# Attention's normalization: the root of the variance taken as exponential of half the logarithm

## Chip, cores and metric

One core of one Trainium2 chip. The metric is the time of one execution on the device, in microseconds (us); of several executions the median.

## What is computed

A graph of 4096 nodes with 128 features and one dense 4096 x 4096 adjacency matrix `adj` goes through four layers. Behind each the input is added and every row is normalized: `(x - mean) / sqrt(var + 1e-5)`.

- Layer 0: `adj @ x`, a message step and a GRU cell.
- Layer 1: hyperbolic maps (norms, tanh, arctanh) around another `adj @ ...`.
- Layer 2, attention: `s = x @ H_v`; `softmax` over `adj * s` where `adj != 0`; the weights times `x`. Its normalization is what the change touches.
- Layer 3: five MLP rounds (of `v` and `u` in turn), each an `adj @ ...` and three 128 x 128 layers with leaky ReLU. The last round's normalization gives the output.

## The kernel before, in words

The nodes are cut into eight blocks of 512 columns, a block into four tiles of 128 nodes (`QT = 4`), and a block's rows of `adj` into eight chunks of 1 MB (`CHUNKS`) in a ring of eight buffers, which SyncE refills as soon as TensorE has used one (`adj_used`). The order on every engine is written out by hand: each engine has a function for a stage and waits on semaphores that count instructions done. On ScalarE a wait is carried by the instruction that follows it.

**Attention.** Block `b` has four rows (`k` = 0 to 3), each of 128 nodes by 4096. VectorE makes a row's masked logits and their maximum (`logits`: two instructions of 128x4096, L1166 and L1445, and `minus_max`, L1169). ScalarE takes the exponential in two halves (`exponentials`, L908). TensorE turns the row in eight groups (`turn`, L675) into PSUM; ScalarE copies each group to SBUF (L937); TensorE multiplies it with the node values (`aggregate_group`, L469). ScalarE's `attn` writes the order down: behind each of a row's eight copies stands what else is due. Behind group 1 and group 5 it is a half of the next row's exponential; behind groups 3 and 7 half of the mask of a row three rows ahead (`mask_half`, L919; three of four rows, the fourth is made by VectorE); behind `(k, g) = ATTN_SQRT = (1, 1)` the root; behind `ATTN_HI = (2, 7)` the rounded copy of the result (`round_attn`, L927).

**Attention's normalization.** `attn_norm(b - 1)` runs on VectorE behind the logits of row 2 of block `b`: it scales and adds the input, takes mean and variance, and, for the last block of a group, writes `var + eps` of the group's tiles to `s_in`. The groups are `NORM_PAIRS = ((0, 1), (2, 3), (4, 5), (6,), (7,))`. ScalarE's `small` (L756) takes the root of `s_in` into `s_out`; VectorE's `attn_norm_end` waits for it behind the logits of row 3, takes the reciprocal (L1482) and scales the rows (L1169). So groups that end with blocks 1, 3, 5 and 6 have their root in blocks 2, 4, 6 and 7. Block 7's falls into the first block of MLP round 0 (`tail`): the root behind chunk 2 on ScalarE, `attn_norm` and `attn_norm_end` behind chunks 1 and 2 on VectorE.

**MLP rounds.** Each chunk is split in two: ScalarE rounds it (`round_chunk`, L1008), VectorE subtracts that from the chunk (`subtract_chunk`, L1166), TensorE does three matmuls for each of the chunk's four tiles. The layers of the block before stand between chunks (`stages`). Block 0 of each round is written out, blocks 1 to 7 are a loop of the program (`Fori`). In the last round the output's normalization comes with it: on VectorE `final_ask` behind chunk 4 and `final_end` behind chunk 6, on ScalarE `final_root` (again `small`, L756) behind chunk 5. So within the loop ScalarE does chunks 0 to 5 of block `b`, the root of block `b - 1`, then chunks 6 and 7 and, in the next pass, chunk 0.

**Activation tables.** ScalarE reads a function from a table set. The program's build places an `ACT_TABLE_LOAD` ahead of an activation where it is needed; it shows in the trace under the line of that activation. Two activations exist to bring a load forward: L1109 (root) and L1116 (exponential, ahead of attention's first).

Of the kernel before, what the change touches and what calls it, by code (L numbers as in the profile page):

```python
# [24 lines left out]
ALU = mybir.AluOpType  # L25
ACT = mybir.ActivationFunctionType
# [6 lines left out]
BLOCKS = N // BW  # L33
QT = BW // P
# [8 lines left out]
GRU, HYPER, ATTN, MLP0, ROUNDS = 0, 1, 2, 3, 5  # L43
# [14 lines left out]
NORM_PAIRS = ((0, 1), (2, 3), (4, 5), (6,), (7,))  # L58
# [73 lines left out]
class Steps:  # L132
# [13 lines left out]
    def then(self, instruction):  # L146
        self.count(instruction)
        self.wait()
# [6 lines left out]
def small_before(layer, b):  # L155

    return {ATTN: 0, PASSES - 1: len(NORM_PAIRS)}[layer] + b
# [12 lines left out]
def norm_pair(b):  # L170

    return next(i for i, pair in enumerate(NORM_PAIRS) if b in pair)


def whole(p, c):
    return c in WHOLE_CHUNKS.get(p, ())
# [67 lines left out]
def build(nc, adj, adj_rows, x_feats, weights, columns, rows, out):  # L244
    with ExitStack() as ctx:
        def sb(name, *shape):
            return ctx.enter_context(nc.sbuf_tensor(name, [P, *shape], FP32))

        def sem(name):
            return ctx.enter_context(nc.semaphore(name))  # L250
# [49 lines left out]
        ident = sb("ident", P)  # L300
# [19 lines left out]
        mv = sb("mv", 3 * QT, 2)  # L320
        mask_bias, warm = sb("mask_bias", 1), sb("warm", 2)
        s_in = sb("s_in", 2 * QT)
        s_out = sb("s_out", 2 * QT)
        sc = sb("sc", 6, QT)

        acc = ctx.enter_context(nc.psum_tensor("acc", [P, 2, BW], FP32))
# [21 lines left out]
        bot_copied, mixed_ready = sem("bot_copied"), sem("mixed_ready")  # L348
        squares_ready = sem("squares_ready")
        hyper_asked, hyper_done = sem("hyper_asked"), sem("hyper_done")  # L350
        small_asked, small_done = sem("small_asked"), sem("small_done")
        nodes_ready = sem("nodes_ready")
        hidden_lin, hidden_ready = sem("hidden_lin"), sem("hidden_ready")
# [395 lines left out]
        def _(act):  # L749
# [3 lines left out]
            def small(n, func):  # L753

                act.wait_ge(small_asked, n)
                nc.scalar.activation(s_out[:, :], s_in[:, :], func).then_inc(small_done, 1)  # L756

            def message(c):

                act.wait_ge(x_made, c + 1)  # L760
                made = e[c % len(e)].rearrange("p (q f) -> p q f", q=QT)
                if whole(GRU, c):
                    nc.scalar.activation(x_raw[:, c, :, :], made, ACT.Copy).then_inc(x_raw_ready, 1)
                else:
                    nc.scalar.activation(x_hi[:, c, :, :], made, ACT.Copy).then_inc(x_hi_ready, 1)
# [137 lines left out]
            def exponentials(b, k, h):  # L903

                b, k = (b + 1, 0) if k == QT else (b, k)
                act.wait_ge(logits_ready, b * QT + (k + 1))
                half = ring[:, 2 * k + h, :, :].rearrange("p q w -> p (q w)")
                nc.scalar.activation(half, half, ACT.Exp, bias=minus_max[:, b % 2, k:k + 1],  # L908
                                     accum_out=half_sum[:, b % 2, h, k:k + 1])\
                    .then_inc(probs_ready, 1)  # L910

            def mask_half(n, h):

                b, k = n // QT, n % QT
                act.wait_ge(adj_loaded[2 * k + h], b * 16 + (ATTN * BLOCKS + 1) * 16)
                if n > 1:
                    act.wait_ge(logits_ready, n - 1)
                half = ring[:, 2 * k + h, :, :].rearrange("p q w -> p (q w)")
                nc.scalar.activation(mask[n % 2][:, h * HALF_ROW:(h + 1) * HALF_ROW],  # L919
                                     half.bitcast(UINT32), ACT.Relu, bias=mask_bias[:, 0:1],  # L920
                                     scale=-BIT_STEP).then_inc(mask_made, 1)

            def round_attn(b):

                act.wait_ge(norm_ready, b + 1)
                tiles = slice(b * QT, (b + 1) * QT)
                nc.scalar.activation(split[0][0][:, tiles, :], x_attn[:, tiles, :],  # L927
                                     ACT.Copy).then_inc(attn_hi_ready, 1)

            def attn(b):  # L930

                done = NORM_PAIRS[norm_pair(b - 1)] if b else ()
                ends = b and done[-1] == b - 1
                for k in range(QT):
                    for g in range(GROUPS):
                        act.wait_ge(probs_turned, (b * QT + k) * GROUPS + (g + 1))
                        nc.scalar.activation(turned[g % TURN_BUFS][:, :], e[g % TURN_BUFS][:, :],  # L937
                                             ACT.Copy).then_inc(turn_copied, 1)

                        n = b * QT + k  # L940
                        if g in (1, 5) and n + 1 < BLOCKS * QT:
                            exponentials(b, k + 1, g // (GROUPS // 2))
                        ahead = n + MASK_LEAD
                        if g in (3, 7) and ahead < BLOCKS * QT and ahead % QT in ACT_MASKED:
                            mask_half(ahead, g // (GROUPS // 2))
                        if (k, g) == ATTN_SQRT and ends:
                            small(small_before(ATTN, norm_pair(b - 1)) + 1, ACT.Sqrt)
                        if (k, g) == ATTN_HI and ends:
                            for d in done:
                                round_attn(d)  # L950
# [60 lines left out]
            def round_hi(p, b, after):  # L1011

                for c in range(CHUNKS):
                    if not whole(p, c):
                        round_chunk(p, b, c)
                    after(c)

            def stages(r, b):

                def after(c):  # L1020
                    if HIDDEN_AT <= c < HIDDEN_AT + 4 + (r == 0):
                        mlp(r, b, c - HIDDEN_AT)
                    if r == ROUNDS - 1 and c == LAST_SQRT_AT:
                        final_root(b)

                return after

            for c in range(4):
                message(c)
            for c in (2, 3):  # L1030
                round_chunk(GRU, 0, c)
            for c in range(4, CHUNKS):
                message(c)
# [79 lines left out]
                score_copy(s)  # L1113
            for h in range(2):
                mask_half(1, h)
            nc.scalar.activation(warm[:, 1:2], ident[:, 0:1], ACT.Exp)  # L1116
            for h in range(2):
                exponentials(0, 0, h)
            for h in range(2):
# [1 line left out]
            for b in range(BLOCKS):  # L1121
                attn(b)

            act.wait_ge(adj_used, MLP0 * BLOCKS * CHUNKS)
            for r in range(ROUNDS):
                p = MLP0 + r
                if r == 0:
                    def tail(c):
                        if c == TAIL_SQRT:
                            small(small_before(ATTN, norm_pair(BLOCKS - 1)) + 1, ACT.Sqrt)  # L1130
                        if c == TAIL_HI:
                            round_attn(BLOCKS - 1)

                    round_hi(p, 0, tail)
                else:
                    round_hi(p, 0, stages(r - 1, BLOCKS - 1))
                with act.Fori(1, BLOCKS) as b:
                    round_hi(p, b, stages(r, b - 1))
# [5 lines left out]
        def _(dve):  # L1144
            v = nc.vector
            steps = Steps(dve, dve_steps)
            then = steps.then
# [5 lines left out]
            def at(buffer, b):  # L1153
                return buffer[:, bass.ds(b * QT, QT), :]
# [10 lines left out]
            def tt(o, a, b, op):  # L1165
                return v.tensor_tensor(o, a, b, op)  # L1166

            def ts(o, a, s1, s2, op0, op1=None):
                return v.tensor_scalar(o, a, s1, s2, op0, *([op1] if op1 is not None else []))  # L1169
# [308 lines left out]
            def attn_norm_end(pair):  # L1478

                n = len(pair) * QT  # L1480
                dve.wait_ge(small_done, small_before(ATTN, norm_pair(pair[0])) + 1)
                then(v.reciprocal(s_out[:, 0:n], s_out[:, 0:n]))  # L1482
                for i, b in enumerate(pair):
                    mixed = at(x_attn, b)
                    for q in range(QT):
                        m = i * QT + q
                        last = ts(mixed[:, q, :], mixed[:, q, :], mv[:, m, 0:1], s_out[:, m:m + 1],
                                  ALU.subtract, ALU.mult)
                    last.then_inc(norm_ready, 1)
# [231 lines left out]
```

## Time and profile before

| | |
|---|---|
| median of three runs | 1967.74 us (1967.29, 1967.74, 1971.96) |
| the profiled execution | 1966.16 us, its span 1964.4 us |
| TensorE busy | 1851.9 us (94%) |
| VectorE busy | 1551.2 us (79%) |
| ScalarE busy | 1372.9 us (70%) |
| mean granted clock of TensorE | 0.977 of full speed |

Busy shares are means over stages with different limits, so what a change in one stage is worth is read from that stage: the chain of work that ended last, cut to a stretch, tells which engine the end waits for there, and a timeline of one engine tells what stands between two of its instructions. In a timeline a mark in brackets is the time that the engine sat idle ahead of the instruction, and what it waited for; no mark means no wait worth telling. Starts and durations overlap a little, since the next instruction starts while the last elements of the one before are written.

### The profile page before, as it was taken

How to read it: one execution, taken by the hardware profiler on the slowest of the kernel's cores; microseconds unless marked ns; L12 is line 12 of the kernel's file. 1: busy time of each engine (PE TensorE's matmuls, PEld its weight loads, DVE VectorE, ACT ScalarE, POOL GpSimd, SP SyncE). 2: the span in 40 equal slices, each digit the busy share in tenths (PEclk: the TensorE clock that was granted, in tenths of full speed). 3: DMA queues.
4: the chain of work that ended last, by engine and by line, in shares of the span. 5: the costliest groups of instructions: out<-in, count | busy, mean ns of one | idle time of the engine just before them, and what ended most of it. 6: DMA issues, size and time to landing. Idle time of an engine off the chain costs nothing.

```text
span 1964.4 us, 25945 instructions
## 1 busy us (share of the span) xinstructions
PE 1851.9 (94%) x9176; PEld 1461.8 (74%) x9176; DVE 1551.2 (79%) x1819; ACT 1372.9 (70%) x1399; POOL 0.9 (0%) x8
## 2 busy tenths in 40 slices
PE   8998989989639999999999999999999999999997
PEld 5665654656439999998777778888777788887775
DVE  5667765475788989898588788888888888889997
ACT  4666654446479999999677767777777777776664
POOL 0000000000000000000000000000000000000000
PEclk9999999999859999999999999999999999999999
DMA  9776657878505555555688889999999999989993
GB/s 390 288 269 246 249 193 276 302 266 314 188 19 185 183 174 185 176 173 172 245 326 325 325 333 334 345 343 343 338 336 340 342 342 342 343 342 349 347 347 129
DMA packets 75957, 543.35 MB, mean 277 GB/s; under 512 B 8560, under 2 KB 8688, under 8 KB 10224
## 3 DMA queue, kind: packets, MB, share of 16 engines
q1 hardware_dynamic: 75888, 542.42, 74.7%
q8 instruction: 44, 0.72, 0.1%
q14 instruction: 25, 0.20, 0.0%
HBM read 540.29 MB, written 2.10 MB: 276 GB/s over the span
## 4 chain that ended last, share of the span: by engine, by line
PE 66%; ACT 16%; DVE 11%; issue 5%; DMA 1%; DVEq 0%; ACTq 0%; SPq 0%
PE acc L469 55%; PE epi L469 8%; ACT ring L908 4%; ACT work L937 4%; DVE adj_lo L1166 3%; ACT mask L919 3%; PE epi L675 2%; ACT adj_hi L1008 2%; DMA ring<-in_adj 1%; DVE t L1166 1%; DVE x_gru L1172 1%; DVE fac L1166 1%; DVE t L1172 1%; ACT t L810 1%; DVE x_gru L1169 1%
## 5 line engine op out<-in xcount | busy, mean ns | idle before, releaser
L1166 DVE TENSOR_TENSOR adj_lo<-ring,adj_hi 128x2048 fp32r<-128x2048 f32 x382 | 869.5, 2291 | 229.8 <-ACT adj_hi L1008 229.3
L1008 ACT ACTIVATE adj_hi<-ring 128x2048 fp32r<-128x2048 f32 x382 | 728.2, 1912 | 147.5 <-PE acc L469 132.7
L469 PE MATMUL acc<-adj_hi,value_hi 128*128 128x512 f32 x1280 | 536.1, 419 | 4.8 <-DVE adj_lo L1166 4.8
L469 PE MATMUL acc<-adj_hi,value_lo 128*128 128x512 f32 x1280 | 505.4, 395 | 0.0
L469 PE MATMUL acc<-adj_lo,value_hi 128*128 128x512 f32 x1280 | 504.9, 394 | 0.0
L469 PEld LDWEIGHTS acc<-adj_hi,value_hi 128*128 128x128 f32 x1280 | 244.0, 191 | 73.9 <-issue 24.8
L469 PE MATMUL acc<-x_gru,work 128*128 128x128 f32 x2048 | 278.3, 280 | 18.6 <-ACT work L937 17.9
L469 PEld LDWEIGHTS acc<-adj_lo,value_hi 128*128 128x128 f32 x1280 | 241.5, 189 | 67.2 <-issue 18.9
L469 PEld LDWEIGHTS acc<-adj_hi,value_lo 128*128 128x128 f32 x1280 | 241.1, 188 | 51.4
L469 PEld LDWEIGHTS acc<-x_gru,work 128*128 128x128 f32 x2048 | 249.5, 193 | 33.2 <-ACT work L937 32.4
L1166 DVE TENSOR_TENSOR ring<-ring,xT 128x4096 f32<-128x4096 f32 x32 | 141.6, 4426 | 30.3 <-ACT mask L919 28.9
L675 PE MATMUL epi<-ident,ring 128*128 128x128 f32 x1024 | 153.1, 275 | 12.1 <-ACT ring L908 12.1
L937 ACT ACTIVATE work<-epi 128x512 f32<-128x512 f32 x256 | 142.1, 619 | 21.5 <-PE epi L675 21.5
L1445 DVE CUSTOM_DVE_ANT_0 ring<-ring,mask 128x4096 f32<-128x4096 f32 x32 | 141.6, 4425 | 1.1
L908 ACT ACTIVATE ring<-ring,minus_max 128x2048 f32<-128x2048 f32 x64 | 130.0, 2031 | 4.3 <-DVE minus_max L1169 4.3
L675 PEld LDWEIGHTS epi<-ident,ring 128*128 128x128 f32 x1024 | 121.7, 143 | 12.5 <-ACT ring L908 12.5
L469 PE MATMUL acc<-ring,lift_all 128*128 128x512 f32 x272 | 120.5, 595 | 1.5 <-DMA ring<-in_adj 1.5
L955 ACT ACTIVATE t<-epi,cols 128x512 f32<-128x512 f32 x80 | 55.1, 689 | 92.4 <-PE epi L469 92.4
L469 PE MATMUL epi<-t,w 128*128 128x512 f32 x192 | 98.8, 596 | 7.5 <-DVE t L1172 5.7
L919 ACT ACTIVATE mask<-ring,mask_bias 128x2048 bf16<-128x2048 uint32 x50 | 101.7, 2039 | 0.0
L469 PEld LDWEIGHTS acc<-ring,lift_all 128*128 128x128 f32 x272 | 50.9, 190 | 59.3 <-issue 55.7
L1172 DVE SCALAR_TENSOR_TENSOR t<-t 128x512 f32<-128x512 f32 x120 | 82.2, 685 | 6.8 <-ACT t L955 6.5
(167 smaller groups left out, 1569.4 us busy)
## 6 DMA issues: line engine op xcount, KB each, us to landing
ring<-in_adj SPq DMA_DIRECT2D x448, 1024.0 KB, 4.8
ring<-in_adj_rows SPq DMA_DIRECT2D x64, 1024.0 KB, 4.9
out<-x_gru SPq DMA_DIRECT2D x8, 256.0 KB, 5.4
xT<-in_x_feats SPq DMA_DIRECT2D x1, 1024.0 KB, 11.8
w<-in_weights SPq DMA_DIRECT2D x1, 963.0 KB, 21.6
xT<-in_x_feats SPq DMA_DIRECT2D x1, 768.0 KB, 7.8
xT<-in_x_feats SPq DMA_DIRECT2D x1, 256.0 KB, 2.7
brow<-in_rows SPq DMA_DIRECT2D x1, 256.0 KB, 23.2
```

The source lines that it names most:

```text
L469: return nc.tensor.matmul(o, lhsT, rhs, start=start, stop=stop)
L675: last = nc.tensor.transpose(e[g % TURN_BUFS][:, q * P:(q + 1) * P], row[:, j * P:(j + 1) * P], ident[:, :])
L810: last = nc.scalar.activation(unused[:, q * F:(q + 1) * F], value[:, j, 0:F], ACT.Square, accum_out=y_sq[:, j:j + 1])
L908: nc.scalar.activation(half, half, ACT.Exp, bias=minus_max[:, b % 2, k:k + 1], accum_out=half_sum[:, b % 2, h, k:k + 1])\
L919: nc.scalar.activation(mask[n % 2][:, h * HALF_ROW:(h + 1) * HALF_ROW], half.bitcast(UINT32), ACT.Relu, bias=mask_bias[:, 0:1], scale=-BIT ...
L937: nc.scalar.activation(turned[g % TURN_BUFS][:, :], e[g % TURN_BUFS][:, :], ACT.Copy).then_inc(turn_copied, 1)
L955: nc.scalar.activation(o[:, :], x, ACT.Identity, bias=cols[:, c:c + 1]).then_inc(hidden_lin, 1)
L1008: nc.scalar.activation(hi[hi_buffer(p, b, c)][:, :, :], ring[:, c, :, :], ACT.Copy).then_inc(hi_ready, 1)
L1166: return v.tensor_tensor(o, a, b, op)
L1169: return v.tensor_scalar(o, a, s1, s2, op0, *([op1] if op1 is not None else []))
L1172: return v.scalar_tensor_tensor(o, a, s, b, op0, op1)
L1445: then(v.tensor_tensor_reduce(out=row, in0=row, in1=off, scale=1.0, scalar=LOWEST, op0=ALU.subtract, op1=ALU.max, accum_out=row_max[:, :]))
```

## The change

The reciprocal root `(var + eps)^-0.5` of attention's normalization is taken as `exp(-0.5 * ln(var + eps))`, and refined on VectorE by one Newton step, `r * (1.5 - 0.5 * r * r * v)`, in place of the reciprocal. The logarithm waits for `s_in` as the root did; the exponential waits for the logarithm by a semaphore of its own. The table set that holds both functions is loaded by name ahead of attention's first exponential, in place of the warming exponential. The output's normalization in the last round keeps its root.

```diff
-        s_out = sb("s_out", 2 * QT)
+        s_out, s_log = sb("s_out", 2 * QT), sb("s_log", 2 * QT)
...
+            def attn_root(b):
+
+                n = len(NORM_PAIRS[norm_pair(b)]) * QT
+                act.wait_ge(small_asked, small_before(ATTN, norm_pair(b)) + 1)
+                nc.scalar.activation(s_log[:, 0:n], s_in[:, 0:n], ACT.Ln).then_inc(log_taken, 1)
+                act.wait_ge(log_taken, norm_pair(b) + 1)
+                nc.scalar.activation(s_out[:, 0:n], s_log[:, 0:n], ACT.Exp,
+                                     scale=-0.5).then_inc(small_done, 1)
...
                         if (k, g) == ATTN_SQRT and ends:
-                            small(small_before(ATTN, norm_pair(b - 1)) + 1, ACT.Sqrt)
+                            attn_root(b - 1)
...
-            nc.scalar.activation(warm[:, 1:2], ident[:, 0:1], ACT.Exp)
+            nc.scalar.preload_act_table_set("natural_log_exp_and_others")
             for h in range(2):
                 exponentials(0, 0, h)
...
                         if c == TAIL_SQRT:
-                            small(small_before(ATTN, norm_pair(BLOCKS - 1)) + 1, ACT.Sqrt)
+                            attn_root(BLOCKS - 1)
...
                 dve.wait_ge(small_done, small_before(ATTN, norm_pair(pair[0])) + 1)
-                then(v.reciprocal(s_out[:, 0:n], s_out[:, 0:n]))
+                rough, variance, half = s_out[:, 0:n], s_in[:, 0:n], s_log[:, 0:n]
+                then(tt(half, rough, rough, ALU.mult))
+                then(tt(half, half, variance, ALU.mult))
+                then(ts(half, half, -0.5, 1.5, ALU.mult, ALU.add))
+                then(tt(rough, rough, half, ALU.mult))
```

## Rows read from the trace of the kernel before

**Rows 1.** The page, the chain that ended last: shares of the span by engine.

```profile
PE 66%; ACT 16%; DVE 11%; issue 5%; DMA 1%; DVEq 0%; ACTq 0%; SPq 0%
```

**Rows 2.** The chain of waits from 640 to 900 us: shares by line.

```profile
by line: ACT ring L908 23.1%; ACT work L937 22.6%; PE acc L469 19.3%; ACT mask L919 17.4%; PE epi L675 8.5%; issue 4.8%; ACT L756 1.5%; ACT L908 1.5%; ACT value_hi L927 1.2%; ACT s_out L756 0.2%
```

**Rows 3.** Groups by line, ScalarE's table loads: busy us, mean ns | idle before.

```profile
L821 ACT ACT_TABLE_LOAD x31 | 39.8, 1283 | 0.6
...
L756 ACT ACT_TABLE_LOAD x5 | 6.4, 1283 | 0.1
...
L908 ACT ACT_TABLE_LOAD x4 | 5.1, 1283 | 0.1
...
L763 ACT ACT_TABLE_LOAD x1 | 1.3, 1283 | 0.7 <-PEq L1715 0.7
```

**Rows 4.** ScalarE's timeline, block 3, no root: start us, us, line, what.

```profile
730.12 2.06 ACT L908 ACTIVATE ring<-ring,minus_max 128x2048 f32<-128x2048 f32 x1
...
732.10 1.63 ACT L937 ACTIVATE work<-epi 128x512 f32<-128x512 f32 x3
734.44 0.60 ACT L937 ACTIVATE work<-epi 128x512 f32<-128x512 f32 x1 [0.71 <-PE epi L675]
...
740.26 2.00 ACT L908 ACTIVATE ring<-ring,minus_max 128x2048 f32<-128x2048 f32 x1
```

**Rows 5.** ScalarE's timeline, block 2, with a root.

```profile
681.41 2.07 ACT L908 ACTIVATE ring<-ring,minus_max 128x2048 f32<-128x2048 f32 x1
...
683.59 1.28 ACT L756 ACT_TABLE_LOAD   x1
684.88 0.21 ACT L756 ACTIVATE s_out<-s_in 128x8 f32<-128x8 f32 x1
685.00 1.55 ACT L937 ACTIVATE work<-epi 128x512 f32<-128x512 f32 x3
...
693.93 2.00 ACT L908 ACTIVATE ring<-ring,minus_max 128x2048 f32<-128x2048 f32 x1
```

**Rows 6.** Timelines of VectorE and ScalarE: maxima and the exponentials that wait for them.

```profile
703.59 0.15 DVE L1169 TENSOR_SCALAR minus_max<-row_max 128x1 f32<-128x1 f32 x1
...
706.54 2.06 ACT L908 ACTIVATE ring<-ring,minus_max 128x2048 f32<-128x2048 f32 x1
...
569.51 2.00 ACT L908 ACTIVATE ring<-ring,minus_max 128x2048 f32<-128x2048 f32 x1 [4.05 <-DVE minus_max L1169]
```

**Rows 7.** Timeline of all engines, first block of MLP round 0.

```profile
956.97 1.28 ACT L756 ACT_TABLE_LOAD   x1
...
961.75 0.21 ACT L756 ACTIVATE s_out<-s_in 128x8 f32<-128x8 f32 x1 [3.50 <-DVE s_in L1169]
...
963.83 0.17 DVE L1482 RECIPROCAL s_out<-s_out 128x4 f32<-128x4 f32 x1
...
964.03 1.12 DVE L1169 TENSOR_SCALAR lift_all<-lift_all,mv,s_out 128x128 f32<-128x128 f32 x4
...
967.50 0.48 PE L469 MATMUL acc<-adj_hi,value_hi 128*128 128x512 f32 x1 [0.42 <-DVE adj_lo L1166]
```

**Rows 8.** Waits (us, times, longest), last round; two block windows: PE, PEld, DVE, ACT busy.

```profile
ACT s_out L756 <- DVE s_in L1169: 27.0, 7, 3.9
...
1737.72:1762.30 24.58, 24.58 (x111) 19.73 (x110) 20.69 (x13) 17.56 (x12) 0.00 (x0) 1.00 0.90 345
...
1837.86:1862.78 24.92, 24.23 (x108) 19.35 (x107) 23.54 (x29) 16.37 (x11) 0.00 (x0) 1.00 0.93 347
```

**Rows 9.** Timelines of ScalarE and VectorE, last round.

```profile
1771.56 1.92 ACT L1008 ACTIVATE adj_hi<-ring 128x2048 fp32r<-128x2048 f32 x1 [0.85 <-PE acc L469]
...
1864.19 5.51 ACT L1008 ACTIVATE adj_hi<-ring 128x2048 fp32r<-128x2048 f32 x3
...
1868.69 1.12 DVE L1169 TENSOR_SCALAR x_gru<-t,mv,sc 128x128 f32 x4
1869.73 8.89 DVE L1166 TENSOR_TENSOR adj_lo<-ring,adj_hi 128x2048 fp32r<-128x2048 f32 x4
```

More of the change, by code:

```diff
@@ L350, in build @@
         hyper_asked, hyper_done = sem("hyper_asked"), sem("hyper_done")
+        log_taken = sem("log_taken")
         small_asked, small_done = sem("small_asked"), sem("small_done")
```

## The prediction

> **What bounds the kernel now.** The page's chain of work first: TensorE holds 66% of it and ScalarE 16% [rows 1]. The root that is changed stands in the attention stage and at the start of the next, so the chain is read again there, from 640 to 900 us: ScalarE's lines lead it, and the table loads ahead of the root (L756) and of the next exponential (L908) are on it with 1.5% each [rows 2], which of 260 us is 3.9 us each, or three loads of 1.28 us each: every root in that stretch. By the groups by line, the kernel has five loads at L756, though L756 runs 13 roots, and four at L908 [rows 3]. Four pairs of loads stand inside the attention loop (blocks 2, 4, 6 and 7 end a group); the fifth root falls in the first block of the MLP.
>
> What such a block loses is seen by laying two timelines of ScalarE beside each other, both from the exponential at (row 1, group 1) to the one at (row 2, group 1). Without a root that takes 740.26 - 730.12 = 10.14 us [rows 4]; in it ScalarE runs out of work and waits for TensorE, whose pace is the floor. With a root it takes 693.93 - 681.41 = 12.52 us [rows 5]. So loads and root together cost 2.38 us here, and no way of taking the root can win more than that for each of the four blocks.
>
> **Attention, part by part.** With both functions in one set, the two loads go. What comes in their place is the logarithm, a wait for it on the same engine, and the exponential. One 128x8 activation takes 0.21 us; the next copy starts 0.12 us after the root's start (684.88 to 685.00) [rows 5]. The trace has no activation that waits for the one just ahead of it. Bounds: 0.01 us more than its duration (the root starts that much after its load's end [rows 5]) and 0.15 us; I take 0.03, as VectorE's dependent steps show (0.17 long, 0.20 apart [rows 7]). So 0.21 + 0.03 + 0.12 = 0.36 us stands between the exponential and the copy that follows it 1.98 us after its start in the undisturbed block [rows 4]. From that copy on TensorE sets the pace, so the stretch becomes 10.14 + 0.36 = 10.50 us: **2.02 us saved per block, 8.1 us in four.** The ends are 1.5 us (if VectorE is late, next paragraph) and 2.38 us, so 6.1 to 9.5 us.
>
> VectorE gets four dependent steps for one reciprocal, at 0.20 us each: +0.6 us per group. They stand behind the maximum of row 3, ahead of the mask and the logits of the next block's row 0, whose maximum ended at 703.74; its exponential started at 706.54 [rows 6]. That is 2.80 us of room. The exponential comes 2.02 us earlier, the maximum 0.6 us later: 0.2 us is left, so I cost it at nothing. If that cover goes, each of three blocks pays up to 0.5 us. Rounding the result (L927) comes a row later and doesn't wait.
>
> The warming exponential goes, and its load becomes one written by hand: nothing, as the first exponential then waits 4.05 us for VectorE [rows 6]. No DMA is added or moved, and no queue passed.
>
> **The fifth root** is in MLP round 0. Its load at 956.97 ended 3.5 us before the root could start, so its removal is worth nothing. The Newton steps are on the path: reciprocal at 963.83, scaling at 964.03, the chunk behind it, and TensorE starts with that chunk at 967.50 after waiting for VectorE [rows 7]. 3 x 0.20 = **+0.6 us**, between 0.2 and 0.8.
>
> **The last round** is not named by the change, but pays for it. A load stands where the function isn't in the set known to be loaded: even the program's first Copy has one (L763), and the rounds' loops have none, since they are entered and left with the root's set [rows 3]. Now the last round's loop is entered with the set of logarithm and exponential, and leaves each pass with the root's. At its head neither is known, so I expect a load ahead of chunk 0's Copy and another ahead of the root, seven of each.
>
> The load ahead of the root is free: ScalarE waits 27.0 us in seven times for VectorE there [rows 8], over twice 1.28, and a load runs ahead of the wait, as at 956.97 [rows 7].
>
> The load at the head isn't. A block of an earlier round is TensorE's alone (24.58 of 24.58 us busy); one of the last takes 24.92 us, with TensorE busy 24.23 and VectorE 23.54 [rows 8]: here the path runs round VectorE and ScalarE. Released by VectorE's variance, ScalarE does the root and then chunks 6, 7 and the next block's 0 without a gap, up to 1869.70; VectorE takes up that chunk 0 at 1869.73, as its scaling ends [rows 9]. A load there moves VectorE by its whole 1.28 us. The first pass absorbs it (ScalarE waits 0.85 us for TensorE before each chunk there [rows 9]), six passes do not: 6 x 1.28 = **+7.7 us**, with 6.4 (one more pass absorbed) and 9.0 (none) as ends.
>
> The Trainium skill ("ScalarE: Activation LUTs", What ACT_TABLE_LOAD costs) prices a switch at about 2.66 us, load and drain together. By that the six would cost 16 us, and the sum would be 8.5 us above the time before. The rows speak against it: in rows 5 the load starts as the exponential ahead of it is read out, and the root 1.29 us after that. It is rival E.
>
> **Sum.** -8.1 + 0.6 + 7.7 = +0.2 us. The profiled execution took 1966.16 us (span 1964.4 and 1.76 around it), so it would be 1966.4; the median of the three runs, 1967.74, lies 1.6 above it, and with the same step the forecast is **1967.9 us: no change that can be told.** A measurement of this kernel tells some 0.3%, which is 5.9 us.
>
> **Rivals.**
>
> B. No load at the head of the loop: Copy and Identity are in both sets, and the program may know that either serves. For: nothing in the trace has a Copy where two ways with different sets meet. Against: the first Copy's load [rows 3], which treats Copy as any other function. Then -8.1 + 0.6 = -7.5: **1960.2 us.**
>
> C. Slower: in the loop, the load ahead of the root starts only when the variance has come. The place is ScalarE between chunk 5 and chunk 6 of the last round; it decides if the load stands behind the wait, and then 7 x 1.28 = 9.0 us come on the path beside the head's: **1976.9 us.** Against it stands 956.97 to 961.75 [rows 7], though that root isn't in a loop.
>
> D. The change doesn't do what it says: the set named by hand isn't kept, and logarithm and exponential get a load each. Both then stand ahead of the copy, and the stretch takes 10.50 + 2 x 1.29 = 13.1 us for 12.52 [rows 5]: +0.6 in four blocks, +0.6 and +7.7, in all +10.7: **1978.4 us.** For it: functions that take turns have a load each, 31 of them, at L821 [rows 3]. Against: the one set is asked for by name.
>
> E. Slower too: the load at the head waits until ScalarE is empty, and delays chunk 0 by twice its length: 6 x 2.57 = 15.4 us and -7.5: **1975.6 us.** Rows 5 show no such gap, and nothing shows one behind a plain copy. This is the page's rule at work.
>
> **How the numbers follow.** A, the forecast: 0.61; its own range, with all bounds, is 1964.5 to 1971.5. B 0.27, C 0.05, D 0.04, E 0.03. B must be in the range, C, D and E (0.12) can be out: 1959.0 to 1971.5. Faster by over 0.3% (below 1961.8) is most of B (0.23) and a tail of A (0.03): 0.26. Slower is C, D, E and a tail of A (0.02): 0.14. The rest, 0.60, is within it.
>
> **What would show it.** Right: no load between the first exponential and the end of attention; blocks 2, 4, 6 and 7 shorter by about 2.0 us and the others unchanged; attention ending about 8 us earlier; TensorE's start in round 0 0.6 us longer after it; in the last round a load ahead of chunk 0 on every pass, VectorE waiting for that chunk, and passes of 26.2 us for 24.9. Wrong: loads fewer than 14 in the last round, or passes still of 24.9 us (B), or of 27.5 us (C); loads still at the root in attention (D); or the next block's first exponential waiting for its maximum, which would make the 2.02 us too large.

## The result and the profile after

The changed kernel takes **1958.59 us** (median of six runs, 1955.54 to 1961.23); the kernel before took 1966.70 us (six runs, 1964.90 to 1971.96, the three of the table ahead among them). The ratio is 0.9958, 95% interval 0.9948 to 0.9968: faster by 0.4%, some 8 us. The profiled execution took 1957.01 us, its span 1955.2. The forecast was 1967.9, no change that can be told, and the measured time lies just below its range. (Line numbers moved: L756 of before is now L757, L908 is L918, L937 is L947, L1008 is L1018, L1166 is L1176, L1169 is L1179, L469 is L470; the logarithm is L763, its exponential L765.)

First the table loads, from the groups by line of the kernel after (busy us, mean ns | idle before), which answer to [rows 3]:

```profile
L831 ACT ACT_TABLE_LOAD x31 | 39.8, 1283 | 0.5
...
L1018 ACT ACT_TABLE_LOAD x7 | 9.0, 1283 | 0.1
L757 ACT ACT_TABLE_LOAD x7 | 9.0, 1283 | 0.1
...
L1126 ACT ACT_TABLE_LOAD x1 | 1.3, 1283 | 0.0
```

The loads in attention are gone: none stands at the root's or the exponentials' lines, and L1126 is the one that is asked for by name. In the last round's loop 14 have appeared, seven ahead of a chunk's Copy (L1018) and seven ahead of the output's root (L757). So the loads are those that the forecast named. What they cost isn't what it named.

**Attention.** ScalarE's timeline of the kernel after, the stretch of block 2 that has the root (start us, us, line, what):

```profile
680.58 2.08 ACT L918 ACTIVATE ring<-ring,minus_max 128x2048 f32<-128x2048 f32 x1
...
682.57 0.27 ACT L763 ACTIVATE s_log<-s_in 128x8 f32<-128x8 f32 x1
682.87 0.21 ACT L765 ACTIVATE s_out<-s_log 128x8 f32<-128x8 f32 x1
682.99 1.55 ACT L947 ACTIVATE work<-epi 128x512 f32<-128x512 f32 x3
685.25 0.60 ACT L947 ACTIVATE work<-epi 128x512 f32<-128x512 f32 x1 [0.71 <-PE epi L676]
...
691.07 2.00 ACT L918 ACTIVATE ring<-ring,minus_max 128x2048 f32<-128x2048 f32 x1
```

Exponential to exponential is 691.07 - 680.58 = 10.49 us, where it was 12.52 [rows 5]. The mark of 0.71 us ahead of the fourth copy is the one that the block without a root has [rows 4]: ScalarE is waiting for TensorE again, so the pace is TensorE's. Blocks 4, 6 and 7 read 10.48, 10.48 and 10.47, and the blocks without a root are as before (45.3 us). From the first exponential to the first chunk of the MLP it was 951.44 - 569.51 = 381.93 us and is 942.45 - 568.74 = 373.71: 8.22 us less.

VectorE's timeline of the kernel after, from the maximum of row 3 to the next block's first maximum:

```profile
689.16 0.15 DVE L1179 TENSOR_SCALAR minus_max<-row_max 128x1 f32<-128x1 f32 x1
689.23 0.16 DVE L1176 TENSOR_TENSOR s_log<-s_out 128x8 f32<-128x8 f32 x1
...
689.83 0.17 DVE L1176 TENSOR_TENSOR s_out<-s_out,s_log 128x8 f32<-128x8 f32 x1
690.03 2.14 DVE L1179 TENSOR_SCALAR lift_all<-lift_all,mv,s_out 128x128 f32<-128x128 f32 x8
...
703.33 0.16 DVE L1179 TENSOR_SCALAR minus_max<-row_max 128x1 f32<-128x1 f32 x1
```

The Newton step's four instructions take 690.03 - 689.23 = 0.80 us, 0.20 each. The maximum ends at 703.49, and the next block's first exponential starts at 703.68 without a wait: 0.19 us of room is left.

**MLP round 0.** From the timeline of all engines of the kernel after, which answers to [rows 7]:

```profile
942.45 5.51 ACT L1018 ACTIVATE adj_hi<-ring 128x2048 fp32r<-128x2048 f32 x3 [2.08 <-PE acc L470]
...
954.84 0.15 DVE L1176 TENSOR_TENSOR s_log<-s_out 128x4 f32<-128x4 f32 x1
...
955.62 1.12 DVE L1179 TENSOR_SCALAR lift_all<-lift_all,mv,s_out 128x128 f32<-128x128 f32 x4
...
959.09 0.47 PE L470 MATMUL acc<-adj_hi,value_hi 128*128 128x512 f32 x1 [0.99 <-DVE adj_lo L1176]
```

The first chunk of the kernel before, by ScalarE's timeline:

```profile
951.44 5.51 ACT L1008 ACTIVATE adj_hi<-ring 128x2048 fp32r<-128x2048 f32 x3 [2.08 <-PE acc L469]
```

TensorE's start came 967.50 - 951.44 = 16.06 us after the first chunk, and comes 959.09 - 942.45 = 16.64 after it: +0.58.

**The last round.** Timelines of ScalarE, then of VectorE, of the kernel after, in the pass that answers to [rows 9]:

```profile
1777.05 1.28 ACT L757 ACT_TABLE_LOAD   x1
1780.89 0.21 ACT L757 ACTIVATE s_out<-s_in 128x8 f32<-128x8 f32 x1 [2.56 <-DVE s_in L1179]
1781.01 3.71 ACT L1018 ACTIVATE adj_hi<-ring 128x2048 fp32r<-128x2048 f32 x2
1784.73 1.28 ACT L1018 ACT_TABLE_LOAD   x1
1786.02 5.78 ACT L1018 ACTIVATE adj_hi<-ring 128x2048 fp32r<-128x2048 f32 x3
```

```profile
1780.79 4.50 DVE L1176 TENSOR_TENSOR adj_lo<-ring,adj_hi 128x2048 fp32r<-128x2048 f32 x2
...
1785.52 1.12 DVE L1179 TENSOR_SCALAR x_gru<-t,mv,sc 128x128 f32 x4 [0.15 <-DVE sc L1198]
1786.55 8.89 DVE L1176 TENSOR_TENSOR adj_lo<-ring,adj_hi 128x2048 fp32r<-128x2048 f32 x4
```

The load at 1777.05 only shortens the wait ahead of the root (seven waits, 18.0 us now, 27.0 before [rows 8]). The load at 1784.73 makes chunk 0 late by 1.4 us: it starts 5.01 us behind chunk 6 (1786.02 - 1781.01), and without a load 3.6 us behind it (5.51 us for the three chunks in [rows 9], less 1.9 for the last). VectorE still runs its four subtractions without a mark. A pass takes what it took, by a window of the kernel after from root to root (us, then busy us of PE, PEld, DVE, ACT):

```profile
1830.75:1855.67 24.92, 24.22 (x107) 19.34 (x106) 23.53 (x28) 18.94 (x13) 0.00 (x0) 1.00 0.92 346
```

24.92 us, as in [rows 8]. ScalarE is 2.6 us busier there, which is the two loads, and VectorE is as busy as before. So the spans differ by 9.2 us, of which attention gives 8.2 and MLP round 0 takes 0.6; some 1.6 us more lie in stretches in which no instruction changed. Half of it is ahead of attention; the other half is behind the last pass, where the last eight matmuls took 1.92 us before and 1.16 us after, behind the same wait of 1.50 us (the granted clock over those 2 us reads 0.55 and 1.00). That is not the change: executions of one kernel differ by as much.

### The profile page after: what moved, and what is told of

Read it like the earlier page. It is cut to its first block, busy times and chain, and to the rows that moved or that the text cites. A ratio compares the mean times of both kernels' runs of the same rounds, so it can differ in the third digit from the quotient of the medians.

```text
span 1955.2 us, 25969 instructions
## 1 busy us (share of the span) xinstructions
PE 1850.5 (95%) x9176; PEld 1460.4 (75%) x9176; DVE 1553.5 (79%) x1834; ACT 1379.7 (71%) x1408; POOL 0.9 (0%) x8
## 4 chain that ended last, share of the span: by engine, by line
PE 67%; ACT 14%; DVE 13%; issue 5%; DMA 1%; DVEq 0%; SPq 0%; ACTq 0%
PE acc L470 55%; PE epi L470 8%; DVE adj_lo L1176 5%; ACT work L947 4%; ACT ring L918 4%; ACT mask L929 3%; PE epi L676 2%; DMA ring<-in_adj 1%; DVE t L1176 1%; ACT adj_hi L1018 1%; DVE x_gru L1182 1%; DVE fac L1176 1%; DVE t L1182 1%; DVE x_gru L1179 1%; ACT t L820 1%
## 5 line engine op out<-in xcount | busy, mean ns | idle before, releaser
L1176 DVE TENSOR_TENSOR adj_lo<-ring,adj_hi 128x2048 fp32r<-128x2048 f32 x382 | 869.5, 2291 | 227.2 <-ACT adj_hi L1018 226.6
L1018 ACT ACTIVATE adj_hi<-ring 128x2048 fp32r<-128x2048 f32 x382 | 728.3, 1912 | 138.3 <-PE acc L470 122.7
L470 PE MATMUL acc<-adj_hi,value_hi 128*128 128x512 f32 x1280 | 535.1, 418 | 6.3 <-DVE adj_lo L1176 6.3
L470 PE MATMUL acc<-adj_hi,value_lo 128*128 128x512 f32 x1280 | 504.8, 394 | 0.0
L470 PE MATMUL acc<-adj_lo,value_hi 128*128 128x512 f32 x1280 | 504.2, 394 | 0.0
L470 PEld LDWEIGHTS acc<-adj_hi,value_hi 128*128 128x128 f32 x1280 | 243.6, 190 | 75.7 <-issue 26.4
L470 PEld LDWEIGHTS acc<-adj_lo,value_hi 128*128 128x128 f32 x1280 | 240.9, 188 | 67.3 <-issue 18.9
L470 PE MATMUL acc<-x_gru,work 128*128 128x128 f32 x2048 | 277.9, 280 | 11.6 <-ACT work L947 10.9
L470 PEld LDWEIGHTS acc<-adj_hi,value_lo 128*128 128x128 f32 x1280 | 240.8, 188 | 51.3
L470 PEld LDWEIGHTS acc<-x_gru,work 128*128 128x128 f32 x2048 | 249.5, 193 | 25.2 <-ACT work L947 24.4
L1176 DVE TENSOR_TENSOR ring<-ring,xT 128x4096 f32<-128x4096 f32 x32 | 141.6, 4425 | 22.5 <-ACT mask L929 21.2
L947 ACT ACTIVATE work<-epi 128x512 f32<-128x512 f32 x256 | 142.7, 620 | 23.3 <-PE epi L676 23.3
L918 ACT ACTIVATE ring<-ring,minus_max 128x2048 f32<-128x2048 f32 x64 | 130.0, 2031 | 4.5 <-DVE minus_max L1179 4.5
L470 PE MATMUL acc<-ring,lift_all 128*128 128x512 f32 x272 | 120.6, 595 | 1.4 <-DMA ring<-in_adj 1.4
L470 PE MATMUL epi<-t,w 128*128 128x512 f32 x192 | 98.8, 596 | 7.5 <-DVE t L1182 5.8
L470 PEld LDWEIGHTS acc<-ring,lift_all 128*128 128x128 f32 x272 | 50.8, 190 | 59.4 <-issue 55.7
```

The costliest lines, as they stand in the source:

```text
L470: return nc.tensor.matmul(o, lhsT, rhs, start=start, stop=stop)
L1018: nc.scalar.activation(hi[hi_buffer(p, b, c)][:, :, :], ring[:, c, :, :], ACT.Copy).then_inc(hi_ready, 1)
```

## The experiments

Two theories of the last round stood against each other. **Cover**: VectorE isn't ready for chunk 0 when ScalarE delivers it, so a load of 1.28 us is hidden. **Path**: the loads do cost about 7.7 us as forecast, and something else gave the same back. The first three experiments tell them apart; the others price the parts of the change in attention. Ratios are to the kernel before, on the same chip.

### The root's set loaded once, ahead of the last round

```diff
+                if r == ROUNDS - 1:
+                    nc.scalar.preload_act_table_set("sqrt_and_others")
                 if r == 0:
                     def tail(c):
```

> The changed kernel with the root's table set loaded by hand once, ahead of the last round, so that its loop is entered and left with the same set and holds no loads. Theory 'cover': in the changed kernel the load at the head of a pass (1.28 us) delays chunk 0 on ScalarE, but VectorE takes chunk 7 first after its scaling and comes to chunk 0 some 2.2 us later (1869.73 plus one subtraction of 2.2 us, for a chunk ready at 1869.70 in the kernel before). So the load is hidden, taking all 14 away gains nothing: the time of the changed kernel, passes of 24.9 us. Rival 'path' (the step of the prediction): the head loads delay VectorE by 1.28 us on six passes; without them the kernel is 7.7 us faster than the changed one, about 0.992 of the kernel before, with passes of 24.9 us against 26.2.

1958.9 us (four runs; before 1968.39, 19 runs), ratio 0.995 (0.9933 to 0.9967). The loop is entered and left with the root's set and has no load. ScalarE's timeline of this kernel:

```profile
1831.27 0.21 ACT L757 ACTIVATE s_out<-s_in 128x8 f32<-128x8 f32 x1 [3.87 <-DVE s_in L1181]
1831.39 5.51 ACT L1018 ACTIVATE adj_hi<-ring 128x2048 fp32r<-128x2048 f32 x3
```

The wait ahead of the root is back at 3.87 us, chunks 6, 7 and 0 follow each other as in [rows 9], and the pass is still 24.93 us (the next root starts at 1856.20). Taking the loads away gives nothing back: the path theory falls.

### The loads alone, in the kernel before

```diff
+                if r == ROUNDS - 1:
+                    nc.scalar.preload_act_table_set("natural_log_exp_and_others")
```

> The kernel before, with its roots in attention as they were, and only the set of logarithm and exponential loaded by hand ahead of the last round, so that the last round's loop gets its 14 loads without anything else of the change. Cover: the time of the kernel before within 0.1%, passes of 24.9 us. Path: 6 x 1.28 = 7.7 us slower (ratio 1.004), passes of 26.2 us. If the loads cost and the attention gained more than read, this kernel would show it.

1967.23 us (ten runs), ratio 0.9993 (0.9983 to 1.0002), with the 14 loads in place and attention as before. Passes are 24.92 us (roots at 1816.79 and 1841.71). The loads of the last round cost nothing by themselves either. That also says why: entering the loop with a set that isn't the one it leaves with is enough for two loads in every pass, though Copy runs without one under the set of the logarithm (the rounds ahead of the last, in the kernel after) and under the root's (the kernel before).

### Three loads at the head of the loop instead of one

```diff
                 with act.Fori(1, BLOCKS) as b:
+                    if r == ROUNDS - 1:
+                        nc.scalar.preload_act_table_set("natural_log_exp_and_others")
+                        nc.scalar.preload_act_table_set("exp_and_others")
+                        nc.scalar.preload_act_table_set("natural_log_exp_and_others")
                     round_hi(p, b, stages(r, b - 1))
```

> The changed kernel with two more table loads at the head of every pass of the last round (three there, 3.85 us). Cover: 2.2 us of it are hidden, so a pass grows by 3.85 - 2.2 = 1.6 us to about 26.5 us, six passes by 10 us; VectorE then waits for chunk 0 and for nothing more than before ahead of chunk 7. Path: each load its full length, so 6 x 2.57 = 15.4 us more than the changed kernel. If ScalarE has still more room than VectorE's order tells, nothing.

1972.18 us (ten runs), ratio 1.0021 (1.0011 to 1.0031): 13.6 us more than the changed kernel, and 13.3 more than the kernel with the root's set on the same chip. The time alone, between the 10 us of cover and the 15.4 of path, doesn't decide; the rows do. Timelines of ScalarE, then of VectorE, of this kernel:

```profile
1836.97 3.71 ACT L1018 ACTIVATE adj_hi<-ring 128x2048 fp32r<-128x2048 f32 x2
1840.69 1.28 ACT L1149 ACT_TABLE_LOAD   x1
1841.98 1.28 ACT L1150 ACT_TABLE_LOAD   x1
1843.27 1.28 ACT L1151 ACT_TABLE_LOAD   x1
1844.57 5.52 ACT L1018 ACTIVATE adj_hi<-ring 128x2048 fp32r<-128x2048 f32 x3
```

```profile
1842.51 2.29 DVE L1180 TENSOR_TENSOR adj_lo<-ring,adj_hi 128x2048 fp32r<-128x2048 f32 x1
1846.52 6.70 DVE L1180 TENSOR_TENSOR adj_lo<-ring,adj_hi 128x2048 fp32r<-128x2048 f32 x3 [1.73 <-ACT adj_hi L1018]
```

Here the cover runs out and can be read off. The four subtractions have come apart: one runs at 1842.51, as the scaling ends, and the wait stands ahead of the second. So the first of the four is chunk 7, which ScalarE had rounded before the loads, and chunk 0 is the second. Three loads make chunk 0 late by 4.0 us: it starts 1844.57 - 1836.97 = 7.60 us behind chunk 6, for 3.6 without a load. That is the three loads and some 0.1 us by which two copies in a row overlap. VectorE comes to it at 1846.52, and one subtraction of 2.2 us behind 1842.51 would be 1844.71: it is late by 1.8 us. So **2.2 us are covered**, one subtraction, and the 1.4 us of one load fit under it.

The size came out larger than the 10 us expected, and that is accounted for. The six passes between the seven roots in the loop are 27.36, 26.74, 27.26, 26.73, 26.75 and 26.73 us, so four are longer by 1.8, which is what VectorE is late. The pass ahead of them is longer by 1.6, and two by another 0.5 to 0.6: 1.6 + 6 x 1.8 + 1.1 = 13.5 us. In those two TensorE was granted less of its clock, behind waits for VectorE of 1.96 us (up to 1799.77) and 1.95 us (up to 1853.87). Windows of this kernel at the first:

```profile
1795.00:1800.00 5.00, 3.04 (x13) 2.18 (x13) 5.00 (x4) 3.36 (x3) 0.00 (x0) 1.00 0.94 353
1800.00:1805.00 5.00, 5.00 (x14) 3.35 (x14) 3.54 (x3) 2.49 (x2) 0.00 (x0) 0.66 0.50 208
```

The third figure from the end is the granted clock: 1.00, then a mean of 0.66. At the second, 1855 to 1860 reads 0.68.

### No Newton step

```diff
-                then(tt(half, rough, rough, ALU.mult))
-                then(tt(half, half, variance, ALU.mult))
-                then(ts(half, half, -0.5, 1.5, ALU.mult, ALU.add))
-                then(tt(rough, rough, half, ALU.mult))
```

> The changed kernel without the Newton step: it leaves out the four small steps on VectorE, and scales with the exponential as it comes. In attention the stretch from the exponential at row 1, group 1 to the one at row 2, group 1 stays at 10.49 us, as VectorE's steps have room there. In MLP round 0 the time from ScalarE's first chunk to TensorE's start with chunk 3 (16.64 us in the changed kernel, 16.06 in the kernel before) falls by 4 x 0.20 = 0.8 us to 15.8 us. Rival: TensorE's start is set by ScalarE's rounding of that chunk, and nothing changes there.

This kernel leaves the refinement of the root out. One run, 1956.77 us (span 1955.0). The attention stretch is 10.48 us, as with the step: VectorE has the time. In MLP round 0 TensorE starts 958.86 - 943.01 = 15.85 us after the first chunk, 0.79 less than 16.64. By the profile the step costs 0.8 us in the whole kernel, all of it there (attention takes 373.68 us for 373.71), and 0.6 against the reciprocal that it replaces. The time of one run can't show a step of that size.

### The root three groups later

```diff
-ATTN_ASK, ATTN_END, ATTN_SQRT, ATTN_HI = 2, 3, (1, 1), (2, 7)
+ATTN_ASK, ATTN_END, ATTN_SQRT, ATTN_HI = 2, 3, (1, 4), (2, 7)
```

> The changed kernel with the root of attention behind group 4 of row 1, where ScalarE waits 0.71 us for TensorE, and not behind group 1, where TensorE waits for ScalarE. By the cover on ScalarE the 0.35 us of logarithm and exponential are hidden there: the stretch from the exponential at row 1, group 1 to the one at row 2, group 1 falls from 10.49 to 10.14 us, that of a block without a root, in four blocks, 1.4 us in all. Rival: every activation on ScalarE costs its length in this stage, and the stretch stays at 10.49 us.

One run, 1959.2 us. ScalarE's timeline of this kernel, block 2, the same stretch:

```profile
683.64 2.07 ACT L918 ACTIVATE ring<-ring,minus_max 128x2048 f32<-128x2048 f32 x1
...
687.06 0.30 ACT L763 ACTIVATE s_log<-s_in 128x8 f32<-128x8 f32 x1
687.39 0.21 ACT L765 ACTIVATE s_out<-s_log 128x8 f32<-128x8 f32 x1
687.97 0.60 ACT L947 ACTIVATE work<-epi 128x512 f32<-128x512 f32 x1 [0.37 <-PE epi L676]
...
693.78 2.00 ACT L918 ACTIVATE ring<-ring,minus_max 128x2048 f32<-128x2048 f32 x1
...
706.58 2.00 ACT L918 ACTIVATE ring<-ring,minus_max 128x2048 f32<-128x2048 f32 x1
```

Logarithm and exponential now lie where ScalarE waits for TensorE (what is left of that wait is 0.37 us), and the stretch is 10.14 us, that of a block without a root. But the next stretch, to 706.58, is 12.80 us for 12.61: VectorE's maximum ends at 706.54, 0.04 us ahead of the exponential that needs it. The stretch behind it gets 0.05 back (11.95 us), and the block is 46.47 us for 46.67: of the 0.35 us gained, 0.15 are lost again in each of three blocks. Attention takes 372.93 us for 373.71: 0.8 us of the 1.4 expected. The room of 0.19 us in the kernel after was real, and no larger.

### Two loads at the root, and the same two loads three groups later

```diff
+                            nc.scalar.preload_act_table_set("sqrt_and_others")
+                            nc.scalar.preload_act_table_set("natural_log_exp_and_others")
                             attn_root(b - 1)
```

In the second kernel the two lines stand behind group 4 and not ahead of the root at group 1. Both add two loads in blocks 2, 4, 6 and 7, and end with the set that they began with.

> The changed kernel with two table loads put back right ahead of the logarithm in blocks 2, 4, 6 and 7 (the root's set, then the common set again). Behind group 1 TensorE waits for ScalarE, so both loads lie on the path: the stretch from row 1, group 1 to row 2, group 1 grows from 10.49 by 2 x 1.29 to 13.1 us, which is more than the 12.52 us of the kernel before, whose second load stood behind group 5. Four blocks: 10.3 us more than the changed kernel. Rival: the stretch is 12.5 us as before, since it is the number of loads that counts and not their place.

> The changed kernel with the same two loads behind group 4 of row 1 in blocks 2, 4, 6 and 7, the root staying behind group 1. There ScalarE has 0.71 us of waiting ahead of group 5, and 0.44 and 0.73 ahead of the two groups of row 2, so a part is hidden: by laying it out as in the kernel before, where the stretch went on 4.76 us behind the exponential of group 5 that followed a load, the stretch becomes 11.8 us, 1.3 more than 10.49, and 5 us in four blocks. Rival: 13.1 us, the full length of both wherever they stand.

One run each, 1975.94 and 1965.25 us. Later, the stretch is 11.80 to 11.81 us in all four blocks, 1.3 more than without loads. At the root it is 13.20 us in block 2, 2.7 more, as expected. The same 2.57 us of loads cost half as much where half of them falls into ScalarE's wait. But blocks 4, 6 and 7 read 16.04, 14.83 and 14.83, so the four stretches are 17.0 us longer together, where 10.3 were expected. ScalarE's timeline of the kernel with loads at the root, in block 2:

```profile
684.70 1.28 ACT L957 ACT_TABLE_LOAD   x1
685.99 1.28 ACT L958 ACT_TABLE_LOAD   x1
687.28 0.21 ACT L763 ACTIVATE s_log<-s_in 128x8 f32<-128x8 f32 x1
```

From a load's start to what follows it are 1.29 us, and nothing more. The Trainium skill ("ScalarE: Activation LUTs", What ACT_TABLE_LOAD costs) gives 1283 ns for the load, which these rows show, and 1380 ns for a drain on top, of which they show nothing: by its 2.66 us the two would cost an estimated 5.3 us in this block, and they cost 2.7. In block 4 the loads are the same; what differs is TensorE. Its timeline, then windows, of that kernel:

```profile
778.37 1.06 PE L470 MATMUL acc<-x_gru,work 128*128 128x128 f32 x8
...
782.94 2.08 PE L470 MATMUL acc<-x_gru,work 128*128 128x128 f32 x8 [3.08 <-ACT work L947]
784.81 1.06 PE L676 MATMUL epi<-ident,ring 128*128 128x128 f32 x4
```

```profile
780.00:783.00 3.00, 0.06 (x1) 0.06 (x1) 2.96 (x2) 2.95 (x6) 0.00 (x0) 0.85 0.27 112
783.00:786.00 3.00, 3.00 (x14) 3.00 (x15) 2.95 (x4) 0.95 (x3) 0.00 (x0) 0.50 0.00 0
786.00:789.00 3.00, 3.00 (x16) 3.00 (x16) 2.87 (x12) 3.00 (x4) 0.00 (x0) 0.51 0.25 38
789.00:792.00 3.00, 3.00 (x29) 3.00 (x28) 2.96 (x2) 1.24 (x3) 0.00 (x0) 1.00 0.81 311
```

Behind an idle time of 3.08 us the granted clock is 0.50 for some 6 us, and eight matmuls take 2.08 us instead of 1.06. That is what the extra 2.8 us of block 4 are: up to 782.94 the two blocks run alike (5.74 us from the exponential at group 1 to this start).

### All three together

The root behind group 4, the root's set loaded once ahead of the last round, and no Newton step (the refinement is left out).

> The changed kernel with three edits: the root of attention behind group 4 of row 1, the root's table set loaded once by hand ahead of the last round, and no Newton step (the refinement on VectorE is left out). If the three terms are what their traces show, it is 1.4 us (attention), 0.8 us (start of MLP round 0) and 0 us (last round) faster than the changed kernel: about 1956.4 us where that has 1958.6, a ratio of 0.9935 to 0.995 to the kernel before. Rival: the exponential stood behind group 5 is moved late by the root and VectorE's mask waits grow, so that attention gains nothing: 0.8 us alone.

1956.8 us (five runs; before 1967.78, nine runs), ratio 0.9952 (0.9938 to 0.9966), which overlaps the changed kernel's interval: by the time alone the two can't be told apart. By the profile, the stretch with the root is 10.14 us and the next one 12.62, since VectorE without the Newton step isn't late. Blocks 2, 4 and 6 take 46.33 us for 46.67, and attention from its first exponential to the MLP's first chunk 372.31 us for 373.71.

## Why the prediction was wrong

Of the three terms of the sum, two came out as worked out, and one was wrong altogether.

- **Attention, -8.1 us: right.** The stretch was forecast as 10.50 us and is 10.49; the gain of 2.02 us per block is 2.03 to 2.05; the room left for VectorE was forecast as 0.2 us and is 0.19. Shown by the profile after, and from the other side by the root moved back (10.14, and VectorE late at once). Inside the stretch two small errors cancel, which is luck: the logarithm took 0.27 us for the 0.21 assumed, so the first copy starts 2.41 us behind the exponential's start and not 1.98 + 0.36 = 2.34; but by the fourth copy, which waits for TensorE, the delay is 0.35 us (4.67 us behind the exponential for 4.32 [rows 4]).
- **MLP round 0, +0.6 us: right**, +0.58, and the kernel without the Newton step puts it on that step.
- **Where the loads stand: right.** Fourteen in the last round's loop, one at its head and one ahead of the root in each pass, for the reason given, as the loads added to the kernel before show. The one ahead of the root is free, as forecast.
- **What the load at the head costs, +7.7 us: wrong; it is nothing.** The step that failed is "VectorE takes up that chunk 0 at 1869.73, as its scaling ends [rows 9]. A load there moves VectorE by its whole 1.28 us." Two instructions that touch in time were taken for producer and consumer. ScalarE's three chunks that end at 1869.70 are 6, 7 and 0; VectorE's four that begin at 1869.73 are 7, 0, 1 and 2, since `final_end`, the scaling, stands behind chunk 6. The trace prints no chunk numbers; the order in the code gives them, and the description of the kernel ahead of the prediction has it. VectorE comes to chunk 0 one subtraction later, 8.89 / 4 = 2.2 us, and the experiment with three loads measured that cover as 2.2 us. The two neighbouring instructions lay 0.03 us apart by coincidence.

With the right term the sum is -8.1 + 0.6 + 0 = -7.5 us, 1960.2 us by the forecast's own base; 8.1 us was measured between the medians, and the interval of the ratio (6.3 to 10.2 us) holds 7.5. That was also rival B's time, but B isn't what happened: it had no load at the head. The loads are there and are hidden, a case that neither the forecast nor a rival named. C (a load behind the wait) would have left the root's wait at 3.9 us and added 1.28 us to each pass; the wait is 2.6 us and the pass unchanged. D (a load for each function) is out by the groups by line, E (a load that waits until ScalarE is empty, and costs twice its length) by the last round's rows above: the load starts at 1784.73, as chunk 7 ends (1781.01 + 3.71), and chunk 0 follows 1.29 us later.

That the time lies 0.4 us below the range, whose lower end stood on B's time less 1.2 us, is not a second error of mechanism: the sum with the right term, 1960.2, is within it. With three more runs the median of the kernel before came out 1.0 us lower than the base of the sum (1966.70 for 1967.74), and the other 0.6 us are within the interval of the measured gain.

## What to carry to other kernels

Before a delay is put on the path, name the item that the consumer takes next and the one that the producer just made: the count in the code says whether they are the same, and how close two rows lie in time doesn't. If they aren't, what the consumer does in between is cover with a duration in the trace, and one run with the delay made three times as long measures it. A table load has one length, but its price is that of its place: nothing under a subtraction or a semaphore wait, half of it across a wait for TensorE, all of it between two copies that TensorE waits for.

## What the hardware showed that was not expected

**The clock behind a short idle time.** In the kernel with two loads at the root TensorE is idle for 3.08 us in block 2 and for as long in blocks 4 and 6. In block 4 the granted clock then reads 0.50 and 0.51, the level of 1.2 GHz, up to about 789; in block 2, behind the same 3.08 us (up to 688.27), it stays at 1.00, the level of 2.4 GHz, and eight matmuls take 1.16 us. In blocks 6 and 7 the stretch is 1.6 us longer than in block 2; in block 6 the two windows of 3 us from 880 on read 0.68 and 0.75. The kernel before is idle 1.55 us at that place and keeps 1.00 in block 2. The Trainium skill ("TensorE: Matmul & The Clock Gate", Part 1: The HAM clock gate (the "warmup" mystery)) says that the gate is set by how busy the array has been recently, and half rate is one of its states; the windows of block 4 agree with that. The length of the idle time alone doesn't decide. With three loads in the last round the clock fell behind waits of 1.96 and 1.95 us and stayed at 1.00 behind two of 1.94 us (up to 1907.86 and 1934.60). Why block 2 was spared no run here shows, and it stays open. What it means for a price is shown: the same two loads cost 2.7 us in block 2, 4.3 in blocks 6 and 7, and 5.6 in block 4.

**Loads ahead of a Copy.** A loop that is entered with one set and left with another got a load ahead of a plain Copy in every pass, in the changed kernel and in the one before with a load added, and one load by hand ahead of the loop takes all 14 away. Here that is worth nothing that can be measured, because both loads are covered.
